# W2's product in three rounded passes from the eleventh slot on, W1's first pieces moved forward

## The diff under test

From stage c = 10 on ScalarE writes each activated piece twice (rounded into ff_hi, and in fp32 into ff), VectorE writes the difference in place over ff, and TensorE computes W2's piece as hi x hi, lo x hi, hi x lo. W2 is split the same way once for each layer, in slots 10, 12, 14 and 16. On TensorE W1's pieces 0 and 1 move ahead of Win and of the wide product's second half, whose first four blocks are now made in two parts of two, the second one and the token transposes of the next MLP between W2's pieces 1 and 2.

```diff
+    def split_ff(c):
+
+        return c >= BACK
+
+    CONVERT = {BACK + 2 * i: (i + 1) % LAYERS for i in range(LAYERS)}
...
+        at = nc.sbuf_base
         W2T = sb("W2T", [P, LAYERS, FT, P])
+        W2_rest = nc.alloc_sbuf_tensor_at("W2_rest", [P, LAYERS, FT, P], f32r, offset=at)
...
+        ff_hi = sb("ff_hi", [P, 2, CHUNK], f32r)
+        W2_hi = sb("W2_hi", [P, LAYERS, FT, P], f32r)
...
-                if not filling(n) and win_of(n) is not None:
+                if (c is None or not split_ff(c)) and not filling(n) and win_of(n) is not None:
                     win_out(win_of(n))
                 if c is not None:
                     for j in range(FT):
@@ -731,8 +745,13 @@
                         elif c > 0:
                             bw, kw = TURN["W2", c - 1]
                             act.wait_ge(filled[bw], kw + 1)
+                        if split_ff(c):
+                            nc.scalar.activation(ff_hi[:, j % 2, :], bank[b][:, :], ACT.Silu,
+                                                 bias=col("b1", layer(c) * FT + j)).then_inc(ff_hi_ready, 1)
                         nc.scalar.activation(ff[:, j % 2, :], bank[b][:, :], ACT.Silu,
                                              bias=col("b1", layer(c) * FT + j)).then_inc(drained[b], 1)
+                        if split_ff(c) and j == 1 and win_of(n) is not None:
+                            win_out(win_of(n))
...
+                if n in CONVERT:
+                    for i in range(LAYERS):
+                        b, k = TURN["prep", "W2", i]
+                        act.wait_ge(drained[b], k + 1)
+                    nc.scalar.activation(W2_hi[:, CONVERT[n], :, :], W2T[:, CONVERT[n], :, :],
+                                         ACT.Copy).then_inc(W2_hi_ready, 1)
...
+            def ff_lo(c, j):
+
+                b, k = TURN["W1", c, j]
+                dve.wait_ge(drained[b], k + 1)
+                dve.wait_ge(ff_hi_ready, FT * (c - BACK) + j + 1)
+                vv.tensor_tensor(ff_rest[:, j % 2, :], ff[:, j % 2, :], ff_hi[:, j % 2, :].bitcast(fp32),
+                                 ALU.subtract).then_inc(ff_lo_ready, 1)
+
+            def convert(n):
+
+                l = CONVERT[n]
+                last = n - 1 if l == 0 else BATCH * l + BATCH - 1
+                b, k = TURN["W2", min(last, BACK - 1)]
+                dve.wait_ge(filled[b], k + 1)
+                dve.wait_ge(W2_hi_ready, (n - BACK) // 2 + 1)
+                vv.tensor_tensor(W2_rest[:, l, :, :], W2T[:, l, :, :], W2_hi[:, l, :, :].bitcast(fp32),
+                                 ALU.subtract).then_inc(W2_lo_ready, 1)
...
+                if c is not None and split_ff(c):
+                    ff_lo(c, 0)
+                    ff_lo(c, 1)
...
                                             ALU.mult, ALU.add).then_inc(mixed, 1)
+                if c is not None and split_ff(c):
+                    ff_lo(c, 2)
                 if bk is not None:
                     residual("back", 0, bk)
+                if c is not None and split_ff(c):
+                    ff_lo(c, 3)
...
+                    convert(n)
...
+                split = c is not None and split_ff(c)
+
+                def mlp_in(*pieces):
+                    for j in pieces:
+                        ps, full = claim("W1", c, j)
+                        at = slice(j * P, (j + 1) * P)
+                        mm(ps[:, :], W1_hi[:, layer(c), at], yn_hi[:, :], start=True, stop=False)
+                        mm(ps[:, :], W1_lo[:, layer(c), at], yn_hi[:, :], start=False, stop=False)
+                    if 0 in pieces:
+                        pe.wait_ge(yn_lo_ready, c + 1)
+                    for j in pieces:
+                        b, k = TURN["W1", c, j]
+                        mm(bank[b][:, :], W1_hi[:, layer(c), j * P:(j + 1) * P], yn_lo[:, :], start=False,
+                           stop=True).then_inc(filled[b], 1)
+
+                if split:
+                    pe.wait_ge(yn_hi_ready, c + 1)
+                    mlp_in(0, 1)
                 if not filling(n) and win_of(n) is not None:
                     win(win_of(n))
                 if bk is not None:
-                    big(bk, 1, 0, KH)
+                    big(bk, 1, 0, KH // 2 if split else KH)
                 if n <= 0:
                     for f in fr[1:]:
                         front_step(f)
 
                 if c is not None:
-                    pe.wait_ge(yn_hi_ready, c + 1)
-
-                    def mlp_in(*pieces):
-                        for j in pieces:
-                            ps, full = claim("W1", c, j)
-                            at = slice(j * P, (j + 1) * P)
-                            mm(ps[:, :], W1_hi[:, layer(c), at], yn_hi[:, :], start=True, stop=False)
-                            mm(ps[:, :], W1_lo[:, layer(c), at], yn_hi[:, :], start=False, stop=False)
-                        if 0 in pieces:
-                            pe.wait_ge(yn_lo_ready, c + 1)
-                        for j in pieces:
-                            b, k = TURN["W1", c, j]
-                            mm(bank[b][:, :], W1_hi[:, layer(c), j * P:(j + 1) * P], yn_lo[:, :], start=False,
-                               stop=True).then_inc(filled[b], 1)
-
-                    mlp_in(0, 1)
+                    if not split:
+                        pe.wait_ge(yn_hi_ready, c + 1)
+                        mlp_in(0, 1)
                     for f in fr[:1]:
                         front_in(f)
                     b, k = TURN["W2", c]
                     claim("W2", c)
                     for j in range(FT):
-                        drained_of("W1", c, j)
-                        mm(bank[b][:, :], W2T[:, layer(c), j, :], ff[:, j % 2, :], start=(j == 0),
-                           stop=(j == FT - 1)).then_inc(ff_used if j < FT - 1 else filled[b], 1)
+                        if split:
+                            if j == 2:
+                                if bk is not None:
+                                    big(bk, 1, KH // 2, KH)
+                                if mlp_of(n + 1) is not None:
+                                    mlp_tokens(mlp_of(n + 1))
+                            first = FT * (c - BACK) + j + 1
+                            pe.wait_ge(W2_lo_ready, min((c - BACK) // 2 + 1, LAYERS))
+                            pe.wait_ge(ff_hi_ready, first)
+                            hi, lo = W2_hi[:, layer(c), j, :], W2_rest[:, layer(c), j, :]
+                            mm(bank[b][:, :], hi, ff_hi[:, j % 2, :], start=(j == 0), stop=False)
+                            mm(bank[b][:, :], lo, ff_hi[:, j % 2, :], start=False, stop=False)
+                            pe.wait_ge(ff_lo_ready, first)
+                            mm(bank[b][:, :], hi, ff_rest[:, j % 2, :], start=False,
+                               stop=(j == FT - 1)).then_inc(ff_used if j < FT - 1 else filled[b], 1)
+                        else:
+                            drained_of("W1", c, j)
+                            mm(bank[b][:, :], W2T[:, layer(c), j, :], ff[:, j % 2, :], start=(j == 0),
+                               stop=(j == FT - 1)).then_inc(ff_used if j < FT - 1 else filled[b], 1)
                         if j + 2 < FT:
...
-                        if j == (FT - 1 if filling(n) else 1):
+                        if not split and j == (FT - 1 if filling(n) else 1):
                             if mlp_of(n + 1) is not None:
                                 mlp_tokens(mlp_of(n + 1))
...
-    nc = _bacc.Bacc("TRN2", target_bir_lowering=False, num_devices=1)
+    nc = _bacc.Bacc("TRN2", target_bir_lowering=False, num_devices=1, dynamic_dma_scratch_size=1024)
```

More of the change, by code:

```diff
@@ L242, in sequence_block @@
         yn_lo = sb("yn_lo", [P, CHUNK], f32r)
+        at = nc.sbuf_base
         ff = sb("ff", [P, 2, CHUNK])
+        ff_rest = nc.alloc_sbuf_tensor_at("ff_rest", [P, 2, CHUNK], f32r, offset=at)
+        ff_hi = sb("ff_hi", [P, 2, CHUNK], f32r)
+        W2_hi = sb("W2_hi", [P, LAYERS, FT, P], f32r)
         bn = sb("bn", [P, 3, R, 3])
@@ L297, in sequence_block @@
         ff_used = sem("ff_used")
+        ff_hi_ready, ff_lo_ready = sem("ff_hi_ready"), sem("ff_lo_ready")
+        W2_hi_ready, W2_lo_ready = sem("W2_hi_ready"), sem("W2_lo_ready")
         rotation_ready, power_step = sem("rotation_ready"), sem("power_step")
```

## What the kernel has to compute

```python
x = x + _L0_attn_ref(_layernorm(x), ...)      # x: (2, 2048, 1024)
x = x + einsum('bsi,oi->bso', _layernorm(x), w)   # w: (1024, 1024), dequantised + ortho

# _L0_attn_ref: four layers of width 128 on h, (2, 2048, 128)
h = einsum('blv,dv->bld', x, Win) + bin
def body(h, p):
    y = silu(layernorm(h, l1w, l1b))
    y = sconv(y, pr + 1j * pi, lr + 1j * li)  # a decaying, rotating recurrence
    h = h + y * scl
    y = layernorm(h, l2w, l2b)
    y = silu(einsum('bld,fd->blf', y, w1) + b1_)   # 128 -> 512
    y = einsum('blf,df->bld', y, w2) + b2_         # 512 -> 128
    return (h + y, None)
h = layernorm(h, lnl_w, lnl_b)
return einsum('bld,vd->blv', h, Wout) + bout
```

## Baseline

| what | value |
|---|---|
| median of three runs | 899.89 us (897.48 to 900.26) |
| the profiled execution's own time, its span | 899.93 us, 898.1 us |
| TensorE matmul busy | 830.3 us, 92% |
| VectorE busy | 601.0 us, 67% |
| ScalarE busy | 432.3 us, 48% |
| TensorE busy from 300 to 800 us | 96.6% to 99.8% of each 100 us, granted clock 1.00 |
| share of the chain that ended last | PE 81%, DVE 6%, ACT 5%, POOL 4% |
| L1286, W2's product | 256 records, 128.6 us |
| L734, activation of one piece of ff | 128, 687 ns each |
| L970, a subtraction of 128x512 on VectorE | 64, 686 ns each |

### Profiler output for the unedited kernel

How to read it: one execution, slowest core, us unless ns; L and a number is a source line. 1 busy time by engine, 2 the same in 40 slices (tenths; PEclk the granted TensorE clock), 3 DMA queues, 4 the chain that set the end, 5 groups by cost and what they waited for, 6 DMA issues and landing times.

```text
span 898.1 us, 11603 instructions
## 1 busy us (share of the span) xinstructions
PE 830.3 (92%) x3826; PEld 633.5 (71%) x3826; DVE 601.0 (67%) x1265; ACT 432.3 (48%) x770; POOL 366.2 (41%) x534
## 2 busy tenths in 40 slices
PE   5587777887999999999999999999999999999998
PEld 4465555565777777777777777777777777788886
DVE  6678888988576776767676766666666665343442
ACT  5465656767453545565454535454444444412111
POOL 4877876565343443444343423332222223112210
PEclk9688898999999999999999999999999999999999
DMA  8222221321022212222121211111111111121211
GB/s 282 74 85 88 83 92 61 106 72 47 24 72 71 70 49 70 71 72 71 44 70 52 70 48 48 47 48 47 47 48 47 47 47 48 47 94 52 89 71 47
DMA packets 18705, 61.07 MB, mean 68 GB/s; under 512 B 1939, under 2 KB 3030, under 8 KB 18646
## 3 DMA queue, kind: packets, MB, share of 16 engines
q1 hardware_dynamic: 18596, 60.32, 19.4%
q10 hardware_dynamic: 50, 0.01, 0.0%
HBM read 43.55 MB, written 16.78 MB: 67 GB/s over the span
## 4 chain that ended last, share of the span: by engine, by line
PE 81%; DVE 6%; ACT 5%; POOL 4%; issue 3%; DMA 0%; POOLq 0%; ACTq 0%; DVEq 0%
PE bank L1142 15%; PE bank L1144 15%; PE bank L1143 14%; PE bank L1286 11%; PE bank L1136 6%; PE bank L1189 6%; PE bank L1129 4%; PE bank L1122 3%; PE bank L1271 3%; PE bank L1270 3%; PE bank L1276 3%; ACT normed L592 2%; POOL rstd L449 1%; DVE z L1059 1%; DVE z L1052 1%
## 5 line engine op out<-in xcount | busy, mean ns | idle before, releaser
L1142 PE MATMUL bank<-w_hi,x_hi 128*128 128x512 f32 x512 | 210.9, 412 | 1.0 <-DVE x_lo L970 1.0
L1144 PE MATMUL bank<-w_hi,x_lo 128*128 128x512 f32 x512 | 202.9, 396 | 0.0
L1143 PE MATMUL bank<-w_lo,x_hi 128*128 128x512 f32 x512 | 202.4, 395 | 0.0
L734 ACT ACTIVATE ff<-bank,par 128x512 f32<-128x512 f32 x128 | 84.6, 687 | 173.5 <-PE bank L1276 173.5
L449 POOL TENSOR_TENSOR rstd<-var,minus_half 128x4 f32<-128x4 f32 x72 | 77.6, 1078 | 208.6 <-DVE var L900 208.4
L907 DVE TENSOR_TENSOR xr<-bank,xr 128x512 f32<-128x512 f32 x128 | 86.5, 690 | 92.8 <-PE bank L1144 92.8
L432 POOL TENSOR_TENSOR rstd_w<-var_w,minus_half 128x1 f32<-128x1 f32 x64 | 49.1, 768 | 224.5 <-DVE var_w L887 223.0
L1286 PE MATMUL bank<-ff,W2T 128*128 128x512 f32 x256 | 128.6, 601 | 5.7 <-ACT ff L734 5.7
L592 ACT ACTIVATE normed<-bank,shift,rstd 128x128 f32<-128x128 f32 x288 | 107.7, 468 | 25.9 <-POOL shift L451 25.7
L1144 PEld LDWEIGHTS bank<-w_hi,x_lo 128*128 128x128 f32 x512 | 96.5, 189 | 23.4
L895 DVE BATCH_NORM_STATS2 bn<-bank 128x6 f32<-128x256 f32 x144 | 54.6, 422 | 86.7 <-PE bank L1122 86.3
(11 more groups left out here) (139 smaller groups left out, 1344.4 us busy)
## 6 DMA issues: line engine op xcount, KB each, us to landing
xr<-in_L_attn_x_dram SPq DMA_DIRECT2D x36, 512.0 KB, 4.0
out_dram<-xr SPq DMA_DIRECT2D x32, 512.0 KB, 2.9
xin<-in_L_attn_x_dram SPq DMA_DIRECT2D x26, 512.0 KB, 3.4
xr<-in_L_ffn_w_ortho_dram SPq DMA_DIRECT2D x8, 512.0 KB, 3.3
xr<-n_L_ffn_base_packed_dram SPq DMA_DIRECT2D x8, 256.0 KB, 3.6
xr<-in_L_attn_W_dram SPq DMA_DIRECT2D x1, 1024.0 KB, 5.5
z<-in_L_attn_Win_dram SPq DMA_DIRECT2D x1, 512.0 KB, 8.4
normed<-in_L_attn_Wout_dram SPq DMA_DIRECT2D x1, 512.0 KB, 6.7
```

The costliest lines, as they stand in the source:

```text
L734: nc.scalar.activation(ff[:, j % 2, :], bank[b][:, :], ACT.Silu, bias=col("b1", layer(c) * FT + j)).then_inc(drained[b], 1)
L1142: mm(ps, hi, w_h, start=first, stop=False)
L1143: mm(ps, hi, w_l, start=False, stop=False)
L1144: return mm(ps, lo, w_h, start=False, stop=last)
```

## On the chip

The edit saved 0.95% of the run time.

The change took the kernel from 899.85 us to 890.94 us (median of four runs, 887.98 to 892.42): ratio 0.9905, 95% interval 0.9885 to 0.9925. The profiled execution took 890.78 us, its span is 889.0 us against 898.1.

A forecast was written before the change was run, and what follows sets the result against it. The prediction took TensorE as the bound from the eleventh slot on, with VectorE's chain limiting the short slots. Thirteen front slots 7.4 us, eight short slots 3.2 and the last 1.2 make 12 us: 888 us, range 880 to 895.

The forecast's parts named there:

- Three rounded passes save 0.57 us a slot: W2's product on TensorE: three passes at 0.235 us replace 0.86 us; 0.57 a slot after one more switch, 7.4 in thirteen.
- The conversions of W2: W2's split once for each layer, in slots 10, 12, 14 and 16: the prediction's sum gives it no time.
- The waits for ff: TensorE's stop ahead of W2's first matmul for W1's first activated piece: 0.63 us, nine times, 5.7 us, covered by moving W1.
- VectorE takes part of it back in the short slots: Four subtractions, 2.6 us a slot, fill VectorE's 3.10 us idle; short slots shrink by about 0.4 us, not 1.2.
- All eight slots from 24 to 31 are limited by VectorE: Eight short slots, limited by the chain from Wout through mixer and addition: 0.4 us each, 3.2 us gained.
- The last slot, without a mixer: Last of the 22 slots, with no mixer: gains 1.2 us, with no part taken back by VectorE.
- Nothing is counted ahead of the eleventh slot: The sum covers only the 22 slots from the eleventh on; the stretch before has no term.
- The way to the other side that was named: First two subtractions ahead of the mixer's end in VectorE's queue: 22 slots grow by 0.3 us, 906 us; slower 0.05.

## Afterwards

### Why the prediction was right, and which terms missed

The kernel took 890.9 us; 888 was predicted, in a range of 880 to 895, with a gain of 12 us of which 9 came.

A slot below is the distance on TensorE from one group of z transposes to the next.

The main cause of the gain is the new order of TensorE's work: with it alone slots 11 to 32 were 8.7 us shorter than before, with the whole change 10.6. The cheaper product adds only 1.9 us to it as the change stands, since it gains in one kind of slot and loses in the other and pays for its conversions.

With the order alone (W1's first pieces moved forward, W2's product left in fp32) the kernel took 890.2 us: the short slots, those without front work, fell from 22.57 to 21.65 us, since W2's first product no longer waits for its activation; slots with front work didn't change (316.1 us for the thirteen, 316.3 before). The cheaper passes act in the slots with front work: with the order and the split product, and the four conversions of W2 placed where they disturb nothing, these thirteen slots took 308.3 us. In the short slots it is a loss: 21.82 us with it, 21.65 with the order alone.

The main cause of what is missing is the conversion of W2, its split into a rounded and a low part once for each layer, which is four instructions on VectorE in all. Left where the change put them, they made the four slots behind them 5.6 us longer; moved one slot later, with nothing else changed, the kernel took 883.5 us.

Point by point:

- **Three rounded passes save 0.57 us a slot, 7.4 us in thirteen front slots.** Right: without the disturbance by the conversions these slots were 8.0 us shorter than before, 0.61 each (7.8 below the order alone). With it 2.4 us were left.
- **The conversions of W2 had no term in the sum.** This is the step that failed: ScalarE's four copies and VectorE's four subtractions were put at nothing, without a reason. Three of the four on VectorE took 2.1 us in place of 0.69 and stood behind a wait of 1.39 us, directly ahead of the subtraction that empties the bank TensorE needs next. With GpSimd's bias addition held back until they were done they took 0.69 us, and 4.4 of the 5.6 us came back. With the four subtractions one slot later the front slots lost nothing, though ScalarE and VectorE did the same work; it was the place that cost.
- **The waits for ff are worth 0.63 us each, 5.7 in all.** Mechanism right, size too small: 0.92 us in a plain short slot. The idle time in brackets is counted from the modelled end of the matmul before; from start to start, less a pass, it was 0.79 us, and the first product behind it took 0.94 us instead of 0.86.
- **VectorE takes part of it back in the short slots, so they shrink by 0.4 us and not 1.2.** Mechanism right: between the bank that VectorE waits for and the addition of h it rested 0.20 us in a plain short slot, and TensorE waited for it. The loss had the right size, 0.8 us forecast and 0.78 measured (21.04 us with the subtractions left out, 21.82 with them). Both ends were too small, 1.53 us to be had and not 1.2, and 0.75 gained and not 0.4, mostly by the wait for ff, which was worth 0.92 and not 0.63. The 0.78 us is more than the 0.61 that the passes save there. (Back to back the subtractions start 0.60 us apart, where 0.65 was taken.)
- **All eight slots from 24 to 31 are limited by VectorE.** Wrong for slot 24, which has the last Win product: it is 3.7 us longer than a plain short slot before the change (26.25 against 22.57), VectorE is done in time, and the slot gained the full 1.51 us, as much as with the subtractions left out. The eight gained 7.0 us together, 3.2 were forecast.
- **The last slot, without a mixer, gains 1.2 us.** It gained 1.29, but as the sum of two misses. With the subtractions left out it took 19.98 us and gained 1.88; with them TensorE waited for the first one (0.34 us in the trace) and 0.59 us were lost, in a slot where the prediction saw no cost on VectorE.
- **Nothing is counted ahead of the eleventh slot.** TensorE's work doesn't change there, the time did: slot 10's transposes came 1.54 us later. Of this 0.6 us fell in slot 10, where TensorE's granted clock was 0.66 from 220 to 225 us and 1.00 before the change. In seven profiled executions with the same work up to there, slot 9 was reached between 216.5 and 221.6 us, and in two of those that also held the new code (with the bias addition held back, and with the subtractions left out) slot 10 took 26.56 us as it did before. So nothing shows this to be an effect of the change. The changed setting dynamic_dma_scratch_size=1024, which all the new kernels have and the one before has not, was not tried by itself; in the kernel with the order alone the thirteen front slots and the end took what they took before, with it in place.

So 8.0 + 7.0 + 1.3 = 16.3 us gained, 5.6 lost to the conversions and 1.5 to the start make the 9.1 us of the span. That the total lay within 3 us of the forecast is partly luck, two errors of opposite sign: 5.6 us of conversions left out, and 3.8 us too little for the short slots.

The way to the other side that was named, subtractions in VectorE's queue holding up the mixer and TensorE in every slot, shows in the change itself mainly in slots 25 to 32. In the old order it is real: with the split product in the old order the kernel took 950.9 us against 901.3 before, each short slot 2.07 us more than before and the 22 slots 2.3 us on average. The named price of 0.3 us a slot was far too low for that order, which is not the one that the prediction was about.

### What to carry to other kernels

Price each instruction that is added to an in-order queue by what stands right behind it, even if it runs four times in all: here four conversions cost 5.6 us, where the cheaper products of thirteen slots bring 8.0. Ask slot by slot which engine limits it: the cheaper product gained where TensorE set the slot's length and lost 0.17 us a slot where VectorE's subtractions became the limit. Before a wait on a slow partner is put into such a queue, look for the place where the partner is long done; one slot later the same four cost nothing that the slots show. And read a wait on TensorE from start to start, less a pass, not from the bracket alone.

### What the runs showed of the hardware

A VectorE operation with both inputs in SBUF was held up by a GpSimd operation that reads SBUF: 2.14 us for the conversion during GpSimd's addition, 0.69 us without. In the trace after, GpSimd's addition ended at 299.18 us and the conversion at 299.74, 0.55 us later, which is nearly its whole length: it seems to have stood until GpSimd was done. All four conversions of that trace ended 0.55 us after the addition, whether they took 1.2 or 2.1 us, and the addition kept its 2.4 us. The Trainium skill, page "SBUF — State Buffer", section "Who interferes with whom", says that a DVE instruction with two SBUF inputs contends with a GpSimd instruction that reads SBUF, and that the order of issue decides who blocks. The traces agree: the addition came first in all four. The subtractions of x_lo, whose first input is a bank, took 1.28 us for two beside the same addition (from 295.16, in the run with the bias addition held back), as they do without it.

A small operation from SBUF alone was held too: in that run negmean, of 4 columns, started at 297.14 and took 0.60 us, up to 297.74, while GpSimd's addition ended at 297.71; in the kernel after, the 18 of its 72 that ran beside such an addition all ended 0.02 to 0.03 us after it and took up to 1.05, while its median beside none is 0.17.

A product in full fp32 costs as much as 3.7 rounded passes: 0.86 us against 0.235, at a granted clock of 1.00, so three rounded passes save 18%. The Trainium skill, page "FP8 and Floating Point Precision", section "TensorE Precision Notes", has true FP32 as four passes; by an estimate from that and the 0.86 us, one of the four is 0.215 us, a little shorter than a rounded pass here. At equal length three would save 25%. Where the difference comes from was not tried.

The granted clock in one slice ahead of the eleventh slot differed between executions with the same work. Rows of the kernel before, then of the kernel after (busy us of each engine with its count, granted clock, DMA share, GB/s):

```profile
220.00:225.00 5.00, 3.98 (x23) 3.17 (x22) 4.56 (x10) 3.63 (x8) 4.47 (x5) 1.00 0.00 0
```

```profile
220.00:225.00 5.00, 5.00 (x24) 4.53 (x22) 3.00 (x9) 3.67 (x7) 4.52 (x4) 0.66 0.00 0
```

In that slice of the second one TensorE was granted 0.66 of its 2.4 GHz on average, a mixture of its levels of 1.2 and 2.4 GHz. What made the two executions differ stays open.
